# Five written-out instruction queues replaced by newly searched ones, in an eight-core macaron block (layer norms, gated feed-forwards, two attentions)

## The chip, the cores and the metric

The program runs on one Trainium2 chip (trn2), on all 8 cores. The batch of 32 sequences is split evenly, four sequences per core; every core runs the same program on its own four, and no core waits for another. The metric is the device time in microseconds (us) of the slowest core, the median of several runs.

## The reference, cut to what matters

The input is 32 x 256 tokens x 128 channels in float32. Six residual branches follow one another, each on a layer norm of the running value:

```python
x = x + 0.5 * gated_ffn(layernorm(x))          # A
x = x + attention_1_head(layernorm(x))         # B
x = x + 0.5 * gated_ffn(layernorm(x))          # C, the weights of A
x = x + 0.5 * ternary_linear(layernorm(x))     # D
x = x + attention_16_heads(layernorm(x))       # E
x = x + 0.5 * ternary_linear(layernorm(x))     # F, the weights of D

def gated_ffn(x):                              # x_prev: the token before
    r = sigmoid((mu_r * x + (1 - mu_r) * x_prev) @ W_r.T)
    k = (mu_k * x + (1 - mu_k) * x_prev) @ W_k.T
    return r * (square(relu(k)) @ W_v.T)

def attention_16_heads(x):                     # 16 heads of 64 channels
    q, k, v = split(x @ W_qkv + b_qkv)
    k = k + pos_enc
    return concat(softmax(q @ k.T / 8) @ v) @ W_out + b_out
```

## The kernel before, in words

A sequence (256 tokens, two tiles of 128) is called a chain here. Its four chains on a core are 0 to 3. The layers A to E of a chain are short steps spread over four engines: `stats` and `moments` (VectorE, `bn_stats` L521 and `bn_aggr` L526), `deviation` (GpSimd: variance plus eps L531, then the power -1/2, `rstd`, L533), `normalise` (VectorE, two `scalar_tensor_tensor` of 128x128 that write `xn`, L538), `turn` (TensorE transposes, L551), `turned` (ScalarE copy out of PSUM), then the matmuls of the layer. A token such as `B2.normalise` names layer, chain and step. In layer B, `maxima` (L726), `exp0`/`exp1` (ScalarE, L710), `share0`/`share1` (VectorE, L731 and L733) and `mix` (TensorE, L683) follow one another, and `bias` (GpSimd, L544) adds the bias row to x. The weights of the 16-head attention are split in a high and a low part, in six pieces: high by ScalarE (`setup.w1_hi`, L480), low by VectorE or GpSimd (`setup.w1_lo`, L487).

The 16-head attention (E) is cut in 32 pairs of heads, `n0` to `n31`, eight for each chain, in 16 quads `m0` to `m15`, two pairs each, and in `b0` to `b3`, what belongs to a whole chain (the values, and layer F). A pair goes through these steps: TensorE `keys` and `queries` (three matmuls each, L924 to L926); VectorE `sums` (`k_sum`, L1184) and `rest` (`q_lo`, L1174); ScalarE `split_keys` and `split_queries` (L1129, L1135); GpSimd `rest` (`k_lo`, L1244); SyncE `cross` and `place` (two DMAs each, L1276 and L1284), which move the halves into `qk_parts`; TensorE `max0` and `max1` (L941), each followed by a maximum on VectorE (`nm1`, L1170); `turn` (L953), `turned` (ScalarE, L1122), `scores0` and `scores1` (L967 and L968), `exp0` and `exp1` (ScalarE, L1114) and their sums on GpSimd (L1250). A quad goes through TensorE `den` (L1000) and `weigh` (L982), VectorE `turned`, `inverse`, `share`, `o0`, `o1` (L1192, L1196, L1200, L1207), TensorE `project` (L1025) and VectorE `add` (L1214).

The order of the work is written out token by token in the table `ORDER` (L47), one string for each engine, SyncE with its DMA queue included. Each engine works its string off in order; a step waits for its inputs, and everything behind it on that engine waits with it. Buffers are few: PSUM has eight banks, one for all keys (bank 1), one for all queries (bank 0), one for the maxima (bank 2), and one, bank 3, that the values, the quads' first results and layer F use in turn; so `n1.keys` waits for `n0.sums`, and `n1.queries` for VectorE's `n0.rest`. The token `warm.2` issues two transposes of the identity whose result nobody reads.

Two waits in the code matter below. The first maxima of a pair wait for both DMA steps of it, and `place` for both low parts:

```python
eng.wait_ge(crossed[t.at], 32 * (t.n // SLOTS + 1))   # max0, TensorE
eng.wait_ge(placed[t.at], 32 * (t.n // SLOTS + 1))
...
eng.wait_ge(q["q_lo_ready"], t.n + 1)                 # place, SyncE
eng.wait_ge(q["k_lo_ready"], t.n + 1)
```

Of the kernel before, what the change touches and what calls it, by code (L numbers as in the profile page):

```python
# [55 lines left out]
    E1.turn C3.gates C3.values n1.max0 n7.keys D2.turn n4.queries n1.max1 n0.turn b0.values2 n8.keys n0.scores0
    n5.queries n0.scores1 n2.max0 D2.project n1.turn n9.keys n6.queries n2.max1 n1.scores0 n1.scores1 b0.values3
    n3.max0 n2.turn n10.keys n7.queries n2.scores0 n3.max1 m0.weigh0 m0.weigh1 m0.den n4.max0 n3.turn n8.queries
    n2.scores1 n4.max1 n3.scores0 n11.keys n3.scores1 n5.max0 n4.turn E2.turn n9.queries n12.keys n5.max1
    n4.scores0 n4.scores1 m1.den m1.weigh0 m1.weigh1 n10.queries n6.max0 n5.turn m0.project D3.turn n6.max1  # L60
# [15 lines left out]
    n23.max1 n22.turn m9.den m9.weigh0 m9.weigh1 n22.scores0 n24.max0 n22.scores1 n28.queries n23.turn b3.values0
    n24.max1 m9.project n23.scores0 n25.max0 n23.scores1 n29.queries n30.keys n24.turn n25.max1 m10.den m10.weigh0
    m10.weigh1 n24.scores0 n26.max0 n24.scores1 b3.values1 n26.max1 n25.turn m10.project b1.project n27.max0
    n25.scores0 n30.queries n25.scores1 n27.max1 n26.turn m11.den m11.weigh0 m11.weigh1 n28.max0 n26.scores0
    n26.scores1 n31.keys b3.values2 n27.turn n28.max1 m11.project n27.scores0 n27.scores1 n29.max0 n31.queries  # L80
    n28.turn m12.den m12.weigh0 m12.weigh1 n28.scores0 n29.max1 n28.scores1 m12.project n29.turn n30.max0
    m13.weigh0 m13.den m13.weigh1 n30.max1 n29.scores0 n29.scores1 b3.values3 n30.turn n31.max0 m13.project
    n30.scores0 n30.scores1 n31.max1 m14.den m14.weigh0 n31.turn m14.weigh1 n31.scores0 n31.scores1 b2.turn
    m14.project m15.den m15.weigh0 m15.weigh1 b2.project m15.project b3.turn b3.project
    """,
# [1303 lines left out]
```

## Time and profile before

| | before |
|---|---|
| median of 3 runs | 214.31 us (214.09 to 214.51) |
| the profiled execution | 213.77 us, of it 212.1 us of span on its slowest core, 1.7 us around it |
| spans of the eight cores | 211.0 to 212.1 us |
| granted TensorE clock | 0.999 to 1.000 on every core |
| TensorE, matmuls | 202.0 us busy, 95% of the span, 1822 instructions |
| TensorE, weight loads | 169.4 us, 80% |
| VectorE | 156.8 us, 74%, 434 instructions |
| ScalarE | 125.5 us, 59%, 305 instructions |
| GpSimd | 105.4 us, 50%, 170 instructions |
| DMA | 29.63 MB, 140 GB/s on average |

How to read it: a matmul counts as busy until its modelled end, which lies well behind the start of the next one when they run back to back (a 128-column transpose begins 0.11 us after the one before it and is shown as 0.27 us long). So idle time shown for TensorE is shorter than the delay that a wait causes; the delay itself is the distance of two starts less their distance without a wait. A row of the timeline merges neighbours with the same line, so its length runs from the first start to the last end.

### The profile page before, as it was taken

The numbers are of one execution on the slowest core, as the hardware profiler recorded it, in microseconds if no ns is written. First come the engines' busy times: TensorE is split into PE (matmuls) and PEld (weight loads), VectorE is DVE, ScalarE is ACT, GpSimd is POOL, SyncE is SP. The second block draws the span as 40 slices with busy tenths as digits, with TensorE's granted clock in tenths as the row PEclk, the third lists the DMA queues.
The fourth block names the chain that finished last, engine by engine and source line by source line (L and its number), as shares of the span: only waits on it lengthen the run. The fifth ranks groups of instructions, "written<-read, shape, count | busy, mean of one in ns | idle before, by whom it ended". The sixth has DMA issues, their size and how long they took to land.

```text
span 212.1 us, 7032 instructions; the slowest of 8 cores (211.0 to 212.1 us)
## 1 busy us (share of the span) xinstructions
PE 202.0 (95%) x1822; PEld 169.4 (80%) x1822; DVE 156.8 (74%) x434; ACT 125.5 (59%) x305; POOL 105.4 (50%) x170
## 2 busy tenths in 40 slices
PE   5998899999899999999999999999999999999984
PEld 5787688787898787988797887979797897778653
DVE  4768898879799778868776876768857776766454
ACT  5556865565567764876557762855666655544531
POOL 7322615646837776575806584343674524553300
PEclk9999999999999999999999999999999999999999
DMA  3793000002999989989798836696977866460001
GB/s 83 203 288 88 2 0 2 5 0 59 211 238 214 231 180 226 223 184 209 168 216 196 209 90 144 165 223 134 227 166 181 211 131 148 126 151 0 3 3 49
DMA packets 18754, 29.63 MB, mean 140 GB/s; under 512 B 2698, under 2 KB 14492, under 8 KB 18588
## 3 DMA queue, kind: packets, MB, share of 16 engines
q1 hardware_dynamic: 18568, 29.12, 59.0%
q8 instruction: 16, 0.26, 0.6%
q14 instruction: 22, 0.18, 0.3%
q10 hardware_dynamic: 148, 0.07, 0.1%
HBM read 3.49 MB, written 0.52 MB: 19 GB/s over the span
## 4 chain that ended last, share of the span: by engine, by line
PE 77%; DMA 6%; DVE 5%; issue 5%; SPq 3%; ACT 2%; DVEq 1%; POOL 0%; ACTq 0%; POOLq 0%
PE bank L982 13%; PE bank L941 9%; PE bank L967 8%; PE bank L1025 7%; PE bank L968 7%; DMA alpha_b<-in_L_ffn_alpha 4%; PE bank L1000 3%; PE bank L924 3%; PE bank L925 3%; PE bank L926 3%; DMA qk_parts<-halves_of 3%; PE bank L953 2%; PE bank L683 2%; PE bank L672 2%; PE bank L690 2%
## 5 line engine op out<-in xcount | busy, mean ns | idle before, releaser
L1250 POOL TENSOR_TENSOR key_sums<-w_raw 128x256 f32<-128x256 f32 x62 | 44.5, 733 | 27.9 <-ACT w_raw L1114 25.0
L1170 DVE TENSOR_REDUCE nm<-bank 128x2 fp32r<-128x512 f32 x64 | 44.0, 687 | 18.8 <-PE bank L941 11.8
L1114 ACT ACTIVATE w_raw<-bank 128x512 f32<-128x512 f32 x64 | 37.0, 592 | 32.7 <-PE bank L968 31.8
L1244 POOL TENSOR_TENSOR halves_of<-k_sum,halves_of 128x256 fp32r<-128x256 f32 x32 | 23.4, 734 | 32.5 <-ACT halves_of L1129 32.3
L967 PE MATMUL bank<-qk_parts 128*128 128x256 f32 x128 | 33.8, 291 | 0.6 <-DVE x L642 0.3
L1122 ACT CAST qk_parts<-bank 1x256 fp32r<-1x256 f32 x64 | 23.2, 362 | 16.1 <-PE bank L953 14.6
L968 PE MATMUL bank<-qk_parts 128*128 128x256 f32 x128 | 32.5, 281 | 0.0
L982 PE MATMUL bank<-w_raw,v 128*32 128x256 f32 x512 | 31.7, 380 | 0.0
L941 PE MATMUL bank<-qk_parts 128*128 128x256 f32 x128 | 28.5, 304 | 0.7 <-DMA qk_parts<-halves_of 0.5
L967 PEld LDWEIGHTS bank<-qk_parts 128*128 128x128 f32 x128 | 24.1, 189 | 3.3 <-issue 3.0
L982 PEld LDWEIGHTS bank<-w_raw,v 128*32 128x32 f32 x512 | 17.1, 110 | 9.9 <-issue 0.2
L941 PEld LDWEIGHTS bank<-qk_parts 128*128 128x128 f32 x128 | 19.7, 189 | 6.6 <-issue 5.5
L968 PEld LDWEIGHTS bank<-qk_parts 128*128 128x128 f32 x128 | 24.3, 190 | 0.1
L924 PE MATMUL bank<-x_hi,w_hi 128*128 128x256 f32 x64 | 19.7, 307 | 0.0
L1135 ACT ACTIVATE halves_of<-bank,bqkv 128x256 fp32r<-128x256 f32 x32 | 15.0, 470 | 7.5 <-PE bank L926 7.4
L533 POOL TENSOR_TENSOR rstd<-var_eps,minus_half 128x2 f32<-128x2 f32 x23 | 16.9, 735 | 3.8 <-POOL var_eps L531 0.5
L531 POOL TENSOR_SCALAR var_eps<-moments 128x2 f32<-128x2 f32 x23 | 5.0, 220 | 26.9 <-DVE moments L526 26.7
L1025 PE MATMUL bank<-wout,o_T 128*128 128x128 f32 x128 | 17.2, 278 | 1.2 <-DVE o_T L1207 1.2
L925 PE MATMUL bank<-x_lo,w_hi 128*128 128x256 f32 x64 | 18.0, 282 | 0.0
L926 PE MATMUL bank<-x_hi,w_lo 128*128 128x256 f32 x64 | 18.0, 281 | 0.0
L1184 DVE SCALAR_TENSOR_TENSOR k_sum<-bank,bqkv,pos 128x256 f32<-128x256 f32 x32 | 15.1, 472 | 3.7 <-POOL halves_of L1244 2.0
L1174 DVE SCALAR_TENSOR_TENSOR halves_of<-bank,bqkv,halves_of 128x256 fp32r<-128x256 f32 x32 | 15.2, 474 | 3.5 <-ACT halves_of L1135 3.3
(156 smaller groups left out, 416.8 us busy)
## 6 DMA issues: line engine op xcount, KB each, us to landing
qk_parts<-halves_of SPq DMA_DIRECT2D x64, 256.0 KB, 3.9
qk_parts<-halves_of SPq DMA_DIRECT2D x64, 128.0 KB, 3.7
w_raw<-in_L_attn_W_qkv SPq DMA_DIRECT2D x1, 1536.0 KB, 11.8
x<-in_x SPq DMA_DIRECT2D x4, 128.0 KB, 3.9
wout<-in_L_attn_W_out SPq DMA_DIRECT2D x8, 64.0 KB
out<-x SPq DMA_DIRECT2D x4, 128.0 KB, 2.4
w_raw<-in_L_attn_w_qkv SPq DMA_DIRECT2D x1, 192.0 KB, 4.0
pos<-position_table SPq DMA_DIRECT2D x2, 64.0 KB
```

The lines of the kernel that those rows point to most:

```text
L924: eng.matmul(out, w1_hi[:, z, cols], x_hi[:, t.b, :], start=True, stop=False)
L925: eng.matmul(out, w1_hi[:, z, cols], x_lo[:, t.b, :], start=False, stop=False)
L926: eng.matmul(out, w1_lo[:, z, cols], x_hi[:, t.b, :], start=False, stop=True).then_inc(q["k_ready"] if z else q["q_ready"], 1)
L941: mm = eng.matmul(halves(MAX_BANK, S)[:, j, :], q_twice[:, par, t.at, j * P:(j + 1) * P], k_parts[:, par, t.at, :], start=True, stop=True)
L967: eng.matmul(out, k_parts[:, par, t.at, keys], q_twice[:, par, t.at, :], start=True, stop=False)
L968: mm = eng.matmul(out, k_ones[:, par, t.at, keys], q_rest[:, par, t.at, :], start=False, stop=True)
L982: mm = eng.matmul(o_bank(t, f)[tile_rows(g), :], v1[:, c, head, f * Q4:(f + 1) * Q4], p1[:, t.pairs[g // 2].exp_at, g % 2, c, :], start=(c ...
L1025: mm = eng.matmul(out_bank(t, j)[:, j, :], o_T[:, t.slot, f, j * P:(j + 1) * P], wout[:, f * QUADS + t.i, :], start=(f == 0), stop=(f == 1))
L1114: eng.activation(p1[:, t.exp_at, par, :, :], halves(S_BANK[par], S), ACT.Exp, scale=ATTN1_SCALE).then_inc(q["exp_ready"], 1)
L1170: eng.tensor_reduce(nm1[:, t.slot, :, M_ROW[par]], halves(MAX_BANK, S), AX_X, ALU.max, negate=True).then_inc(q["max_ready"], 1)
L1244: eng.tensor_tensor(k_lo[:, t.at], k_sum[:, t.slot, :], k_hi[:, t.at].bitcast(F32), ALU.subtract).then_inc(q["k_lo_ready"], 1)
L1250: eng.tensor_tensor(key_sums[:, t.n // 2 % 2, 2 * (t.n % 2) + par, :], p1[:, t.exp_at, par, 0, :], p1[:, t.exp_at, par, 1, :], ALU.add).th ...
```

## The change: what it does

The five strings of `ORDER` are replaced by others. No step is added or removed but one: TensorE's string has one more `warm.2` (behind `C2.turn`). No instruction, wait, buffer or tile outside the table changes; the table is one line longer, so every line number behind it is higher by one in the kernel after. The description of the change says that the tables of all queues were searched anew with a model in which normalisations and GpSimd instructions beside them share a port.

```diff
     pe="""
-    A0.turn warm.5 A0.keys A0.gates warm.2 A1.turn A0.values warm.2 setup.attn0_w A2.turn A1.keys warm.2 setup.tern_sum A1.gates
...
+    A0.turn warm.5 A0.keys A0.gates warm.2 setup.attn0_w A0.values A1.turn warm.2 A2.turn warm.2 setup.tern_sum A1.keys A2.keys
...
```

The rest of the table tells a reader little; these are the places that are spoken of below. A row here is one or more equal neighbours, `x2` is their number, and `bank7` and the like are PSUM banks.

First place, TensorE, the turn of B1 to B2 (`xn` is a normalised tile, L551 its transposes `turn`; L602 `A3.values`, L661 `queries`, L664 `values`, L494 `setup.bqkv`, L683 `B0.mix`, L672 `B1.scores`, L690 `B0.weigh`). Before:

```order
L661 MATMUL bank6<-xT,w_A 128x256
L664 MATMUL bank4<-wT,xT 128x128 x2
L602 MATMUL bank5<-wT,work 128x128 x2
L551 MATMUL bank7<-ident,xn 128x128 x2
L683 MATMUL bank0<-work 128x128 x4
L672 MATMUL bank6<-xT,work 128x256 x2
L661 MATMUL bank7<-xT,w_A 128x256
L494 MATMUL bank3<-ident,bqkv_rows 128x24
L690 MATMUL bank1<-work 128x256 x2
```

After:

```order
L603 MATMUL bank5<-wT,work 128x128 x2
L662 MATMUL bank6<-xT,w_A 128x256
L665 MATMUL bank4<-wT,xT 128x128 x2
L495 MATMUL bank3<-ident,bqkv_rows 128x24
L684 MATMUL bank0<-work 128x128 x4
L673 MATMUL bank6<-xT,work 128x256 x2
L552 MATMUL bank7<-ident,xn 128x128 x2
L691 MATMUL bank1<-work 128x256 x2
```

`B2.turn` (L551, then L552, into bank 7) stood ahead of `B0.mix` and stands behind `B1.scores` now, and the small transpose of the biases has moved ahead of `B0.mix`.

The same place on GpSimd (L531 and L533 are a `deviation`, L544 a `bias`, L487 a piece of `w1_lo`; the first row is `rstd` of B2). Before:

```order
L533 TENSOR_TENSOR rstd<-var_eps,minus_half 128x2
L544 TENSOR_TENSOR x<-x,bproj_b 128x256
L487 TENSOR_TENSOR w1_lo<-w1_raw,w1_hi 128x512
L531 TENSOR_SCALAR var_eps<-moments 128x2
L533 TENSOR_TENSOR rstd<-var_eps,minus_half 128x2
```

After:

```order
L534 TENSOR_TENSOR rstd<-var_eps,minus_half 128x2
L545 TENSOR_TENSOR x<-x,bproj_b 128x256 x3
L488 TENSOR_TENSOR w1_lo<-w1_raw,w1_hi 128x512
L532 TENSOR_SCALAR var_eps<-moments 128x2
L534 TENSOR_TENSOR rstd<-var_eps,minus_half 128x2
```

One `bias` stood between `B2.deviation` and the piece of the low weights; now all of `B0.bias`, `B1.bias` and `B2.bias` stand there.

Second place, VectorE, the first pair of the 16-head attention (L642 `C1.update`, L1184 `sums` of n0 and n1, L538 `C2.normalise`, L1174 `n0.rest`). Before:

```order
L642 TENSOR_TENSOR x<-x,work 128x256
L1184 SCALAR_TENSOR_TENSOR k_sum<-bank1,bqkv,pos 128x256
L538 SCALAR_TENSOR_TENSOR xn<-x,moments,rstd 128x128 x2
L1174 SCALAR_TENSOR_TENSOR halves_of<-bank0,bqkv,halves_of 128x256
L1184 SCALAR_TENSOR_TENSOR k_sum<-bank1,bqkv,pos 128x256
L738 TENSOR_TENSOR x<-x,bank5 128x256
```

After:

```order
L643 TENSOR_TENSOR x<-x,work 128x256
L1185 SCALAR_TENSOR_TENSOR k_sum<-bank1,bqkv,pos 128x256
L522 BN_STATS stats<-x 128x6 x2
L539 SCALAR_TENSOR_TENSOR xn<-x,moments,rstd 128x128 x2
L527 BN_AGGR moments<-stats 128x2 x2
L1185 SCALAR_TENSOR_TENSOR k_sum<-bank1,bqkv,pos 128x256
L1175 SCALAR_TENSOR_TENSOR halves_of<-bank0,bqkv,halves_of 128x256
```

`n0.rest` (L1174, then L1175) had `n0.sums` and `C2.normalise` ahead of it; now `D1.stats` (L522), `D1.moments` (L527) and `n1.sums` (L1185) stand ahead of it too.

Third place, VectorE, quad 11 (L1170 maxima of n27 and n28, L1174 `n30.rest`, L770 `b1.update`, L1192 `m11.turned`, L1196 `m11.inverse`, L1200 `m11.share`, L1207 `m11.o0` and `m11.o1`). Before:

```order
L1170 TENSOR_REDUCE nm1<-bank2 128x2 x2
L1174 SCALAR_TENSOR_TENSOR halves_of<-bank0,bqkv,halves_of 128x256
L770 SCALAR_TENSOR_TENSOR x<-bank3,rstd,x 128x128 x2
L1192 STREAM_TRANSPOSE den_turned<-bank7 128x256
L1196 RECIPROCAL inverse<-den_turned 128x8
L1170 TENSOR_REDUCE nm1<-bank2 128x2
L1200 STREAM_TRANSPOSE share1<-inverse 128x256
L1207 TENSOR_TENSOR o_T<-bank6,share1 128x256 x2
```

After:

```order
L1171 TENSOR_REDUCE nm1<-bank2 128x2 x2
L1193 STREAM_TRANSPOSE den_turned<-bank7 128x256
L1197 RECIPROCAL inverse<-den_turned 128x8
L1175 SCALAR_TENSOR_TENSOR halves_of<-bank0,bqkv,halves_of 128x256
L1201 STREAM_TRANSPOSE share1<-inverse 128x256
L1208 TENSOR_TENSOR o_T<-bank6,share1 128x256 x2
L1171 TENSOR_REDUCE nm1<-bank2 128x2
```

`b1.update` has gone from here (it stands behind `n31.rest` now), and `m11.turned` and `m11.inverse` stand ahead of `n30.rest`.

## Rows read from the trace of the kernel before

**Rows 1.** Busy time by stage; the first row names the columns
```profile
core 0: us, PE busy (x) PEld busy (x) DVE busy (x) ACT busy (x) POOL busy (x), PEclk, DMA share, GB/s
...
18.00:48.00 30.00, 28.31 (x176) 23.85 (x174) 25.44 (x85) 18.87 (x54) 14.14 (x23) 1.00 0.03 7
48.00:58.00 10.00, 9.47 (x62) 7.98 (x61) 8.38 (x32) 5.67 (x15) 7.04 (x14) 1.00 0.60 133
...
73.00:181.00 108.00, 107.89 (x1101) 90.41 (x1089) 80.51 (x191) 67.75 (x161) 59.29 (x89) 1.00 0.80 183
```

**Rows 2.** TensorE, 20.5 to 26.5 us: start, length, engine, line, idle
```profile
25.91 0.30 PE L551 MATMUL bank<-ident,xn 128*128 128x128 f32 x1 [0.75 <-DVE xn L538]
26.37 0.35 PE L683 MATMUL bank<-work 128*128 128x128 f32 x1 [0.16 <-DVE work L733]
```

**Rows 3.** VectorE, 23.5 to 26.6 us
```profile
23.73 2.02 DVE L538 SCALAR_TENSOR_TENSOR xn<-x,moments,rstd 128x128 f32<-128x128 f32 x2 [0.48 <-POOL rstd L533]
```

**Rows 4.** GpSimd, 22 to 26 us
```profile
23.60 0.73 POOL L544 TENSOR_TENSOR x<-x,bproj_b 128x256 f32<-128x256 f32 x1
24.29 1.32 POOL L487 TENSOR_TENSOR w_lo<-w_raw,w_hi 128x512 fp32r<-128x512 f32 x1
```

**Rows 5.** All engines, 12 to 19.3 us
```profile
12.21 0.60 PE L586 MATMUL bank<-xT,wT 128*128 128x256 f32 x2
...
13.08 0.38 PE L1297 MATMUL bank<-ident 128*128 128x128 f32 x2
13.12 0.29 DVE L433 TENSOR_REDUCE tern<-w_raw 128x1 f32<-128x128 f32 x1 [1.08 <-DMA alpha_b<-in_L_ffn_alpha]
...
18.17 0.61 DVE L538 SCALAR_TENSOR_TENSOR xn<-x,moments,rstd 128x128 f32<-128x128 f32 x2
...
18.67 0.56 PE L551 MATMUL bank<-ident,xn 128*128 128x128 f32 x2 [0.55 <-DVE xn L538]
```

**Rows 6.** VectorE, 26.6 to 35 us
```profile
26.60 1.29 DVE L487 TENSOR_TENSOR w_lo<-w_raw,w_hi 128x512 fp32r<-128x512 f32 x2
...
33.48 0.68 DVE L538 SCALAR_TENSOR_TENSOR xn<-x,moments,rstd 128x128 f32<-128x128 f32 x2 [0.69 <-POOL rstd L533]
```

**Rows 7.** VectorE, groups by shape, mean ns of one
```profile
L521 DVE BATCH_NORM_STATS2 stats<-x 128x6 f32<-128x128 f32 x40 | 9.7, 283 | 1.4 <-DMA x<-in_x 0.6
L526 DVE BATCH_NORM_AGGREGATE moments<-stats 128x2 f32<-128x6 f32 x48 | 7.8, 174 | 0.2
```

**Rows 8.** All engines, 50 to 58 us
```profile
50.12 0.48 DVE L1174 SCALAR_TENSOR_TENSOR halves_of<-bank,bqkv,halves_of 128x256 fp32r<-128x256 f32 x1
...
50.51 0.47 DVE L1184 SCALAR_TENSOR_TENSOR k_sum<-bank,bqkv,pos 128x256 f32<-128x256 f32 x1
...
51.75 1.12 SPq L1284 DMA_DIRECT2D qk_parts<-halves_of  x2
...
57.82 0.35 PE L941 MATMUL bank<-qk_parts 128*128 128x256 f32 x1 [0.53 <-DMA qk_parts<-halves_of]
```

**Rows 9.** All engines, 64.5 to 66.5 us
```profile
64.72 0.73 POOL L1244 TENSOR_TENSOR halves_of<-k_sum,halves_of 128x256 fp32r<-128x256 f32 x1
...
64.88 0.86 DVE L642 TENSOR_TENSOR x<-x,work 128x256 f32<-128x256 f32 x1
...
65.99 0.36 PE L967 MATMUL bank<-qk_parts 128*128 128x256 f32 x1 [0.31 <-DVE x L642]
```

**Rows 10.** All engines, 70.6 to 72 us
```profile
70.86 0.75 ACT L1122 CAST qk_parts<-bank 1x256 fp32r<-1x256 f32 x2 [0.64 <-PE bank L953]
...
71.75 0.36 PE L967 MATMUL bank<-qk_parts 128*128 128x256 f32 x1 [0.23 <-ACT qk_parts L1122]
```

**Rows 11.** All engines, 177.4 to 182 us
```profile
177.73 0.60 DVE L770 SCALAR_TENSOR_TENSOR x<-bank,rstd,x 128x128 f32<-128x128 f32 x2
...
178.25 0.44 DVE L1192 STREAM_TRANSPOSE den_turned<-bank 128x256 f32<-128x256 f32 x1
...
181.56 0.68 PE L1025 MATMUL bank<-wout,o_T 128*128 128x128 f32 x4 [0.47 <-DVE o_T L1207]
```

More of the change, by code:

```diff
@@ L56 @@
[L56 to L60, printed above, removed]
@@ L76 @@
[L76 to L80, printed above, removed]
@@ L81 @@
[L81 to L84, printed above, removed]
+    B3.values B2.mix D0.turn B3.scores D0.project C1.turn B2.weigh C1.keys C1.gates B3.mix E0.turn C1.values
@@ L124 @@
-    C3.moments D1.stats n2.sums D1.moments n1.rest C3.normalise n3.sums n2.rest D1.update n4.sums E1.stats
-    E1.moments n5.sums C2.branch n0.max0 E1.normalise n3.rest n0.max1 n6.sums C2.update E1.low n1.max0 D2.stats
-    D2.moments n7.sums n4.rest C3.branch C3.update n1.max1 D3.stats n8.sums n5.rest n2.max0 n9.sums D2.update
-    n2.max1 n6.rest D3.moments n3.max0 E2.stats n3.max1 E2.moments n10.sums n7.rest n4.max0 E2.normalise n8.rest
-    n4.max1 n11.sums m0.turned n5.max0 m0.inverse m0.share m0.o0 m0.o1 n9.rest E2.low m1.turned n5.max1 n12.sums
@@ L139 @@
-    n23.max1 m9.turned n27.rest n29.sums m9.inverse m9.share m9.o0 m9.o1 n24.max0 n24.max1 n28.rest m9.add
-    n25.max0 n25.max1 m10.turned n30.sums m10.inverse m10.share m10.o0 n26.max0 m10.o1 n26.max1 n29.rest m10.add
-    n27.max0 n27.max1 n30.rest b1.update m11.turned m11.inverse n28.max0 m11.share m11.o0 m11.o1 n28.max1 n31.sums
-    m11.add b2.finish n29.max0 m12.turned n31.rest m12.inverse m12.share m12.o0 m12.o1 n29.max1 m12.add n30.max0
+    B0.normalise A1.branch A1.update B1.stats B1.moments A2.branch A2.update B1.normalise B2.stats B0.maxima
@@ new lines @@
+    n0.rest B3.update n2.sums C3.stats C3.moments n1.rest n3.sums D1.update E1.stats E1.moments C3.normalise
+    n2.rest n4.sums n0.max0 C2.branch n5.sums C2.update n3.rest E1.normalise D2.stats D2.moments n0.max1 n6.sums
+    E1.low n1.max0 n4.rest n7.sums n1.max1 C3.branch C3.update n5.rest n2.max0 D3.stats n8.sums n2.max1 D2.update
+    n6.rest E2.stats E2.moments n3.max0 n3.max1 D3.moments E2.normalise n9.sums n7.rest n4.max0 n10.sums m0.turned
+    n4.max1 m0.inverse n11.sums n8.rest m0.share n5.max0 m0.o0 m0.o1 n5.max1 n9.rest m1.turned n12.sums m1.inverse
@@ new lines @@
+    n6.max0 n13.sums E2.low m0.add n10.rest n6.max1 n7.max0 m1.share m1.o0 m1.o1 n7.max1 n11.rest n14.sums n8.max0
+    D3.update n12.rest E3.stats n8.max1 E3.moments n15.sums m1.add n13.rest n9.max0 n9.max1 m2.turned m2.inverse
+    n10.max0 m2.share n14.rest n16.sums n10.max1 m2.o0 m2.o1 n11.max0 m3.turned m3.inverse n15.rest m3.share
+    n11.max1 n17.sums m4.turned n12.max0 n18.sums n16.rest m3.o0 m3.o1 n12.max1 n13.max0 m2.add n17.rest n19.sums
+    m4.inverse m4.share n13.max1 n14.max0 E3.normalise m4.o0 n14.max1 n20.sums m4.o1 n18.rest m3.add b0.finish
```

176 lines of the change are left out of this document (94 added, 82 removed).

## The prediction

> **What bounds the kernel now.** I read the busy time by stage first, then what ended TensorE's idle time, then the chain of waits, then the timelines around each wait. By stage [rows 1] the reader is to see that TensorE is the bound: it is busy for 107.89 of the 108 us from 73 to 181, for 28.31 of 30 from 18 to 48, and for 9.47 of 10 from 48 to 58. Since the change adds two transposes to TensorE and takes nothing from it, it can only gain where TensorE waits, and whatever it saves on another engine counts only there.
>
> A matmul's shown end lies late: a wait costs more than the idle time shown, by the part of the instruction in front that would have overlapped, about 0.16 us (0.27 shown against a distance of 0.11 between transposes, 0.28 against 0.12 for the 256-column ones). So I add 0.16 to each idle time. The delays ahead of TensorE's instructions that I use are then: `B0.turn` 0.55 + 0.16 = 0.71 [rows 5]; the second half of `B2.turn` 0.75 + 0.16 = 0.91 and `B0.mix` 0.16 + 0.16 = 0.32 [rows 2]; `n0.max0` 0.53 + 0.16 = 0.69 [rows 8]; `n0.scores1` 0.31 + 0.16 = 0.47 [rows 9]; `n2.scores0` 0.23 + 0.16 = 0.39 [rows 10]; `m11.project` 0.47 + 0.16 = 0.63 [rows 11]. Together 4.1 us, most of what can be won between the opening and the tail.
>
> The widest of them is the port. `B2.normalise` took 2.02 us for its two instructions [rows 3]; B0's took 0.61 [rows 5]. The first began at 23.73, inside `B0.bias` on GpSimd (23.60 to 24.33), the pair ended at 25.75, and the piece of low weights beside it ran from 24.29 to 25.61 [rows 4]: the second instruction ended about 0.15 us after it. So 1.41 us of waiting for GpSimd stood ahead of the two shares that release `B0.mix`.
>
> **The change part by part.** The whole is a re-ordering, so each term is what TensorE's delay becomes.
>
> *Opening.* TensorE's `tern_sum` needs VectorE's sum of the ternary weights, which waits for the last small load and runs at 13.12 [rows 5]. `A1.keys`, 12.21 to 13.08 until the next transposes [rows 5], 0.87 us, was done ahead of it and is now behind it. So TensorE idles there and has 0.87 more to do before `B0.turn`, where it waited 0.71 for `B0.normalise`; that step moves ahead of `A1.branch` on VectorE and is no longer the later of the two. Result: 0.87 - 0.71 = 0.16 later at most, less what the freed small waits give. I take +0.1; bounds 0 and +0.87 (if the 0.71 was no slack). `A1.stats`, moved ahead of the copy of the mixing factors, delays the first keys by up to 0.57 (two of 0.283, [rows 7]), but the load at 13.12 hides all of it: 0.
>
> *B stage.* The shares lose `B2.normalise` (2.02) ahead of them and get one piece of low weights, 1.29 / 2 = 0.65 [rows 6]. They can release `B0.mix` at 26.37 - 2.02 + 0.65 = 25.0. TensorE no longer has `B2.turn` ahead and has the bias transpose, so it is there at 24.99 + 0.11 = 25.1. That is 1.27 earlier; 0.22 of transposes is still owed and 0.11 is already paid: -1.16. I take -1.1; bounds -1.23 (both delays) and 0. Then the lead must be carried: `C0.normalise` waited 0.69 us for its `rstd` [rows 6], and in the new order GpSimd has two more biases and a piece of weights ahead of that deviation. I charge +0.2; bounds 0 and +0.69.
>
> *Start of the 16 heads.* `n0.max0` waits for `place`, issued from 51.75 on, landing just ahead of 57.82 [rows 8]. VectorE's `n0.rest` (ended at 50.60) gets `D1.stats`, `D1.moments` and `n1.sums` ahead: 2 x 0.283 + 2 x 0.174 + 0.47 = 1.38 us [rows 7, 8]. VectorE comes here about 0.9 earlier, so `n0.rest` ends at 50.60 - 0.9 + 1.38 = 51.1; SyncE was still busy with `cross` then and will have finished earlier, so `place` goes out 0.6 earlier at the most certain, and it no longer shares the queues with `n1.cross`, which now stands behind `n1.place`. Release of `n0.max0`: 57.2 at the latest of these, 56.2 if TensorE itself is last; I take 56.4. That is 1.4 earlier, with `n5.keys` (0.36, three starts of 0.12) not yet done: an advance of 1.06 against 0.8 carried in: -0.2; bounds -0.5 and +0.55. The added `warm.2` (0.22) lies in this stretch, in front of `n2.keys`, which waits for `n1.sums`: 0, or 0.22 if that wait is gone.
>
> *n0.scores1* waited for `C3.update`, 0.86 us long beside a low half of the keys on GpSimd (64.72 to 65.45) [rows 9]. TensorE gets here with `n8.keys`, `n2.max0`, `D2.project` and `n1.turn` more behind `n0.scores0`, while `C3.values` is later by one group only: -0.4 of 0.47; bounds -0.47 and 0. *n2.scores0* had 2 x 0.36 us of matmuls between it and `n2.turn`, too few for the two copies of 0.75 [rows 10]; now there are `n3.max0`, `n1.scores1` and one group, 0.24 + 0.48 + 0.36 = 1.08: -0.35 of 0.39. *m11.project* waited for a VectorE chain that began with `b1.update` at 177.73, ahead of `m11.turned` at 178.25 [rows 11]; `m11.turned` and `m11.inverse` now go first and `b1.update` (0.60) has left: -0.5 of 0.63. Nothing else waits for `b1.update` soon: its bank is next used by `b3.values2`, several steps later, and its store ends long before the last one.
>
> *Waits not there before.* The new order will have its own, which no row shows. Nearest rows: 0.11 us idle in 108 us of the steady part [rows 1] from below, and the 0.47 + 0.39 + 0.63 just counted from above. I take +0.45; bounds 0 and +1.5.
>
> Sum: 0.1 - 1.1 + 0.2 - 0.2 - 0.4 - 0.35 - 0.5 + 0.45 = -1.8 us. The profiled execution took 213.77, so 212.0 for its like; it lies 0.54 under the median of 214.31, which gives **212.5 us**.
>
> **A rule weighed.** Rows 3 and 4 show the wait ending with GpSimd's instruction. The Trainium skill, "SBUF — State Buffer", section "SBUF: two separate sides", says that whichever of a two-input VectorE instruction and a GpSimd instruction starts first holds the shared port pair for the whole instruction. The trace agrees (0.15 us behind GpSimd's end). By this rule the change does not abolish the wait: the order now puts three biases in a row, 0.73 us each [rows 4], next to `B2.normalise`.
>
> **The rivals.**
> *The port wait is only moved* (6%). `B2.normalise` waits for two biases, 1.46 us. `B2.turn` now has `B0.mix` and `B1.scores` between, some 1.8 us, which speaks against it; but B1's maxima stand behind it on VectorE. It gives back about 0.9: 213.4.
> *Won early, lost at the first pairs* (14%). The landing of `place` stays at 57.2 to 57.8 whatever TensorE does, so the B stage's 0.9 is waited away, and only the three later waits count, about -0.7: 213.6. For it: [rows 8]; against it: `place` is issued earlier and alone.
> *No effect* (9%). Every closed wait opens another of its size, as TensorE is bound: 214.3.
> *Slower through the opening* (11%). `A1.keys` is lost behind the load at 13.12 and the whole 0.87 stays, because VectorE's chain of ternary weights, not TensorE, limits the B stage, so that no lead arises from the new order of B0 to B2: 214.31 + 0.87 = 215.2. It decides if TensorE reaches `tern_sum` more than 0.71 us ahead of that load's sum and `B0.mix` still starts later than 26.4.
> *The forecast* (60%): 212.5, its own range 211.4 to 213.5.
>
> **How the numbers follow.** The lower bounds summed are -3.2 (211.1), the upper ones +3.6, for which all would have to fail together. A measurement here tells about 0.2%, 0.43 us, from no change. Slower: 11% and 1% of the last but one rival, 12%. Same: 9% and the upper edge of the second rival, 13%. Faster: 75%. The range leaves out one in ten on each side: 211.2 to 214.7.
>
> **What would show it.** Right: `B2.normalise` off the path and `B0.mix` starting near 25.1; `n0.max0` near 56.4; no idle time ahead of `n0.scores1`, `n2.scores0` and `m11.project`; 73 to 181 still full. Wrong: TensorE idle for over 1 us ahead of `tern_sum` and `B0.turn` later than 18.9; `B0.mix` later than 26; idle time over 1 us ahead of `n0.max0`; or new waits of more than 1.5 us in the steady part.

## The result, and the profile after

The kernel after took 213.20 us (median of 16 runs, 212.67 to 214.36), the kernel before 213.97 us on the same chip (16 runs, 213.45 to 214.51): a ratio of 0.9966, 95% interval 0.9953 to 0.9979. The medians differ by 0.77 us; 1.8 was forecast. On the chip of e1, e3, e4 and e5 most executions had a lower granted clock on one die or both and are left out, so that few of theirs count.

The page of after, its slowest core (core 3); all other rows below are of core 0 unless said:

```profile
span 211.5 us, 7037 instructions; the slowest of 8 cores (210.8 to 211.5 us)
PE 201.6 (95%) x1824; PEld 169.2 (80%) x1824; DVE 154.2 (73%) x434; ACT 124.9 (59%) x305; POOL 107.5 (51%) x170
PE 79%; DVE 6%; issue 5%; DMA 4%; SPq 2%; POOL 2%; DVEq 1%; ACT 1%; ACTq 0%; POOLq 0%
```

The same stretches as in [rows 1], and then one that is new, busy time by stage:

```profile
18.00:48.00 30.00, 28.81 (x182) 24.63 (x181) 24.64 (x88) 18.76 (x56) 17.08 (x25) 1.00 0.04 11
48.00:58.00 10.00, 10.00 (x69) 8.80 (x68) 9.04 (x32) 6.04 (x17) 7.00 (x12) 1.00 0.79 189
73.00:181.00 108.00, 107.28 (x1068) 90.07 (x1067) 79.03 (x186) 66.69 (x158) 56.74 (x83) 1.00 0.79 180
...
84.00:150.00 66.00, 65.52 (x650) 55.24 (x653) 49.12 (x117) 41.87 (x100) 34.18 (x50) 1.00 0.75 172
```

The early stretches are fuller, as meant: TensorE's 48 to 58 went from 9.47 to 10.00. But 73 to 181 fell from 107.89 to 107.28, and 84 to 150 from 65.97 to 65.52. (That 1068 matmuls lie in 73 to 181 against 1101 says nothing: all 1824 are in the trace, and the first quad's many short ones had been done by 73 us in after.) What TensorE waited for in after, in us, times and the longest in us:

```profile
PE bank L684 <- DVE work L734: 0.7, 1, 0.7
PE bank L1026 <- DVE o_T L1208: 0.7, 1, 0.7
...
PE bank L942 <- issue: 0.4, 2, 0.2
...
PE bank L968 <- ACT qk_parts L1123: 0.3, 1, 0.3
```

The waits of `B2.turn`, `n0.max0`, `n0.scores1`, `n2.scores0` and `m11.project` [rows 2, 8 to 11] have no row here (the L1026 that is left is `m15.project`, of the tail). New are `B3.mix` (L684) and `n7.scores0` (L968), and `max0` (L942) of n2 and n3 with idle time that no engine's result ended, "issue".

One core's trace tells too little for 0.7 us, so I took for each step of TensorE the median of its start over the eight cores, before minus after. Call it the lead. For the stretches in which the order differs I also compared the time at equal work done, which is what is meant below where a lead is given at a time of before. `B0.turn`, up to which all kernels with the new opening have the same order, comes at 17.35 to 17.77 us in the medians of their traces; so leads of different runs compare to about 0.2 us.

| | n0.keys | n0.max0 | m0.den | m4.weigh0 | m13.den | m15.project |
|---|---|---|---|---|---|---|
| start before, us | 47.10 | 56.58 | 73.48 | 110.97 | 189.75 | 205.26 |
| lead of after, us | 0.61 | 1.66 | 2.09 | 0.63 | 0.45 | 0.33 |

At equal work the lead was 1.75 us at 84 us, 0.65 at 110, 0.14 at 174, 0.54 at 181 and 0.33 at 200. So the early gain was there, some 1.75 us, and the pairs between 84 and 150 us gave nearly all of it back. The spans of the median core differ by 0.4 to 0.6 us over all compared runs (211.3 to 211.55 before, 210.95 after), those of the slowest core by 0.2 to 0.5 (211.75 to 212.05, and 211.55). The rest of the 0.77 lies outside the spans, where no row explains it.

### The profile page after: what moved, and what is told of

Read it like the earlier page. It is cut to its first block, busy times and chain, and to the rows that moved or that the text cites. A ratio compares the mean times of both kernels' runs of the same rounds, so it can differ in the third digit from the quotient of the medians.

```text
span 211.5 us, 7037 instructions; the slowest of 8 cores (210.8 to 211.5 us)
## 1 busy us (share of the span) xinstructions
PE 201.6 (95%) x1824; PEld 169.2 (80%) x1824; DVE 154.2 (73%) x434; ACT 124.9 (59%) x305; POOL 107.5 (51%) x170
## 4 chain that ended last, share of the span: by engine, by line
PE 79%; DVE 6%; issue 5%; DMA 4%; SPq 2%; POOL 2%; DVEq 1%; ACT 1%; ACTq 0%; POOLq 0%
PE bank L983 14%; PE bank L942 9%; PE bank L968 8%; PE bank L969 7%; PE bank L1026 7%; PE bank L925 4%; DMA alpha_b<-in_L_ffn_alpha 4%; PE bank L1001 4%; PE bank L926 3%; PE bank L927 3%; PE bank L954 2%; PE bank L1044 2%; PE bank L1045 2%; PE bank L1046 2%; PE bank L684 1%
## 5 line engine op out<-in xcount | busy, mean ns | idle before, releaser
L1115 ACT ACTIVATE w_raw<-bank 128x512 f32<-128x512 f32 x64 | 37.6, 595 | 36.2 <-PE bank L969 34.8
L968 PE MATMUL bank<-qk_parts 128*128 128x256 f32 x128 | 33.9, 290 | 0.4 <-ACT qk_parts L1123 0.3
L942 PE MATMUL bank<-qk_parts 128*128 128x256 f32 x128 | 28.9, 307 | 0.6 <-issue 0.2
L968 PEld LDWEIGHTS bank<-qk_parts 128*128 128x128 f32 x128 | 24.2, 189 | 2.3 <-issue 2.0
L942 PEld LDWEIGHTS bank<-qk_parts 128*128 128x128 f32 x128 | 19.5, 189 | 7.3 <-issue 6.6
L534 POOL TENSOR_TENSOR rstd<-var_eps,minus_half 128x2 f32<-128x2 f32 x23 | 17.9, 777 | 3.8 <-POOL var_eps L532 0.5
L925 PE MATMUL bank<-x_hi,w_hi 128*128 128x256 f32 x64 | 19.1, 299 | 0.0
L1026 PE MATMUL bank<-wout,o_T 128*128 128x128 f32 x128 | 17.2, 279 | 0.8 <-DVE o_T L1208 0.7
L1026 PEld LDWEIGHTS bank<-wout,o_T 128*128 128x128 f32 x128 | 15.5, 191 | 1.3 <-issue 1.2
L1175 DVE SCALAR_TENSOR_TENSOR halves_of<-bank,bqkv,halves_of 128x256 fp32r<-128x256 f32 x32 | 15.2, 474 | 1.7 <-ACT halves_of L1136 1.6
L1185 DVE SCALAR_TENSOR_TENSOR k_sum<-bank,bqkv,pos 128x256 f32<-128x256 f32 x32 | 15.2, 473 | 1.6 <-PE bank L927 1.5
```

The costliest lines, as they stand in the source:

```text
L925: eng.matmul(out, w1_hi[:, z, cols], x_hi[:, t.b, :], start=True, stop=False)
L942: mm = eng.matmul(halves(MAX_BANK, S)[:, j, :], q_twice[:, par, t.at, j * P:(j + 1) * P], k_parts[:, par, t.at, :], start=True, stop=True)
L968: eng.matmul(out, k_parts[:, par, t.at, keys], q_twice[:, par, t.at, :], start=True, stop=False)
L1026: mm = eng.matmul(out_bank(t, j)[:, j, :], o_T[:, t.slot, f, j * P:(j + 1) * P], wout[:, f * QUADS + t.i, :], start=(f == 0), stop=(f == 1))
L1115: eng.activation(p1[:, t.exp_at, par, :, :], halves(S_BANK[par], S), ACT.Exp, scale=ATTN1_SCALE).then_inc(q["exp_ready"], 1)
```

## Where the lead went: two theories

In the trace of after, TensorE, where pair 10's turn stands directly ahead of pair 11's `max0`:

```profile
100.52 0.28 PE L927 MATMUL bank<-x_hi,w_lo 128*128 128x256 f32 x1
100.64 0.28 PE L954 MATMUL bank<-ident_r,nm 128*66 128x128 f32 x2
100.90 0.47 PE L942 MATMUL bank<-qk_parts 128*128 128x256 f32 x2
101.30 0.64 PE L1001 MATMUL bank<-key_sums,ones 128*32 128x256 f32 x8
```

Elsewhere the next instruction starts 0.12 us behind the start of a turn (88.79 and 88.91 in the rows of e14); here `max0` starts 0.26 behind it, and no engine is named for the gap. `max0` of each pair has three semaphore waits in front of it in the code (`crossed`, `placed`, `max_ready`). In the trace their events on TensorE's queue stand at 100.577, 100.683 and 100.788, about 0.105 us apart, then the weights at 100.86. On cores 1 and 4, where this place takes 0.40 us, the three stand 0.106 apart as well, only all of them 0.14 later. This neighbourhood (a turn of a pair, then the `max0` of a later pair) is there 3 times in before's order and 7 times in after's, which also has `E2.turn` ahead of `n5.max0`, the eighth: 0.18, 0.46 and 0.28 us in before; 0.17 to 0.49, median 0.38, in after. (Turns of a whole chain that stand ahead of a `max0`, `b0` and `b1` in before and `C3` in after, are left out: they take 0.26, 0.24 and 0.14 us, and their own two transposes 0.22 elsewhere.) Only three of the eight, n8, n10 and n15, lie between 84 and 174 us; before has one there.

*Theory 1:* the semaphore waits in front of an instruction are worked off one by one, and only a long enough instruction ahead hides them. *Theory 2:* the pairs are bound by data of another engine or a transfer, and any lead is used up there.

## The experiments

All are re-orderings of the tables but three (e6, e7 and e11). Ratios are to before, on the same chip; after's is 0.9966. Each expectation names its own theories, and the line behind it speaks of those.

**e1.** After with the eight neighbours exchanged:

```diff
-... n17.keys n10.turn n11.max0 m3.den ...
+... n17.keys n11.max0 n10.turn m3.den ...
```

> The new tables with eight neighbours exchanged on TensorE: wherever a maxima turn (or E2.turn) stood directly ahead of the next pair's max0, max0 now goes first. Theory 1 (issue): TensorE's sequencer takes about 0.105 us for each of max0's three waits, and a turn of 0.12 us of matmul cannot cover them, so each such neighbourhood costs 0.25 us against 0.05 the other way round; eight of them: 8 x 0.2 = 1.6, a part of it waits for VectorE that stay, so 1.0 to 1.6 us below the new kernel, about 212.0 where before is 214.0 (ratio 0.990). Theory 2 (the lead of the early part is lost because the other engines or the DMA queue can't keep up in the steady part): the exchange changes nothing, ratio 0.9966 as for the new kernel.

Measured: ratio 0.996, 0.991 to 1.001, the profiled execution 212.23 us; lead at `m15.project` 1.15 us against 0.33. That is 0.8 us, less than the 1.0 to 1.6 of theory 1 and not the nothing of theory 2, though the interval of the times alone does not tell it. At equal work the lead falls by 1.1 us between 84 and 174 us (1.85 to 0.76) where after's falls by 1.6, and behind 181 us it holds where after's loses 0.2.

**e3.** The reverse on before: twelve places where a `max0` stood ahead of a turn were turned round.

```diff
-... n10.max0 n9.turn ...
+... n9.turn n10.max0 ...
```

> The kernel before with the opposite exchange: at the twelve places where a max0 stands directly ahead of the turn of an earlier pair, the turn goes first. Theory 1 (issue): each costs 0.2 us more, 12 x 0.2 = 2.4 us, ratio 1.011; TensorE's shown distance from turn to max0 is then about 0.3 to 0.4 at each. Theory 2 (pace of the other engines): turns are a little earlier, which helps ScalarE; same as before or 0.2 us faster, ratio 1.000.

Measured: 217.68 us, ratio 1.0151 (1.0119 to 1.0183), where theory 1 had 1.011; the median core ends 3.3 us later. TensorE at the same kind of place:

```profile
100.00 0.28 PE L969 MATMUL bank<-qk_parts 128*128 128x256 f32 x1
100.40 0.31 PE L954 MATMUL bank<-ident_r,nm 128*66 128x128 f32 x2
100.74 0.48 PE L942 MATMUL bank<-qk_parts 128*128 128x256 f32 x2
```

Turn to `max0` is 0.34 us, and 0.337 or 0.338 in 7 of the 15 places: one size, as a cost of issue has and a wait for data has not. But the turn itself is late too: 0.40 from the scores ahead of it, where matmuls follow each other at 0.12. It no longer has `max0` in front to cover its own wait for VectorE. So the experiment has two costs in it, and the size alone would not have proved theory 1.

**e6.** After with one semaphore for the two (no order changed). ScalarE's `turned` has the same two waits, and they become one too:

```diff
-                    eng.wait_ge(crossed[t.at], 32 * (t.n // SLOTS + 1))
-                    eng.wait_ge(placed[t.at], 32 * (t.n // SLOTS + 1))
+                    eng.wait_ge(moved[t.at], 64 * (t.n // SLOTS + 1))
```

> After, with one semaphore in place of two for the halves that SyncE moves and lays out (each of its four transfers adds 16 to it), so that max0 on TensorE has two waits ahead of it in place of three, in all 32 pairs. Theory 1 (waits are issued one by one, about 0.105 us apart, and the two short matmuls of a turn ahead cover only the first): the eight neighbours turn, max0 get shorter by about 0.1 us each, from a median of 0.37 to 0.27 us; 0.7 us less by the end, 212.5 us against 213.2 for after. Theory 2 (max0 waits there for the data itself, or the loss of 84 to 150 us is another engine's): the same distance of 0.37 us and no change, 213.2.

Measured: 212.18 us (211.88 to 212.74), ratio 0.9929 (0.9914 to 0.9943). The place shown above, now:

```profile
99.51 0.28 PE L926 MATMUL bank<-x_hi,w_lo 128*128 128x256 f32 x1
99.63 0.28 PE L952 MATMUL bank<-ident_r,nm 128*66 128x128 f32 x2
99.79 0.47 PE L940 MATMUL bank<-qk_parts 128*128 128x256 f32 x2
```

0.16 us instead of 0.26, the same data, one wait less. Over the eight places the distances add up to 1.89 us against 2.81. This shows what theory 1 says of the place: the order and the data are the same in both. Some places gain more than the 0.105 of one wait, `n2.turn` to `n3.max0` from 0.49 to 0.23; why, no row tells. But it is not what saves the loss: at 84 us the lead is already 0.7 above after's (2.42 against 1.74; 0.2 of it is the earlier opening of this run), and from there to the end it falls by 1.3, as after's by 1.4. The 0.4 us that e6 adds by 110 us is gone again by 181.

**e7.** Both, exchange and one semaphore.

> After with both: max0 ahead of the turn in the eight neighbours, and one semaphore for two. Theory 1: with max0 behind a long stage of another pair its waits are covered already, so that the merged wait adds little to the exchange alone: 212.2 to 212.5 us, no more than 0.2 below the exchange alone. Theory 2 (the waits cost wherever they stand): a further 0.7 or more, 211.6.

Measured: 212.10 us, ratio 0.9925 (0.9912 to 0.9937), the same as e6: as theory 1 has it, the second remedy adds nothing where the first has been taken. Yet the lead still falls, from 2.7 us at `m0.den` to 1.2 at `m15.project`. From 84 us to the end it falls by 0.9 here and by 0.7 in e1, where after loses 1.4. So of that loss 0.5 to 0.7 us is shown to be the cost of these places, and theory 1 is not the whole.

**e8.** After's tables up to about 80 us on every engine, before's order behind. The cut is behind `m1.den` on TensorE, `n10.split_keys` on ScalarE, `n5.max1` on VectorE, `n11.rest` on GpSimd and `n9.place` on SyncE. The first TensorE steps behind the cut:

```diff
 ... n4.scores1 m1.den
-m1.weigh0 m1.weigh1 n6.max0 n13.keys n5.turn n10.queries m0.project ...
+m1.weigh0 m1.weigh1 n10.queries n6.max0 n5.turn m0.project D3.turn ...
```

> The tables of after up to about 80 us on every engine (TensorE as far as m1.den), and everything behind that in before's order. At 84 us after was ahead of before by 1.7 us. Theory 1 (the lead is given back by after's own order behind 84 us): the lead is kept, 212.3 us (1.6 below before). Theory 2 (the pairs are bound by the pace of something that the order does not change, so that any lead is used up there): the lead shrinks as in after, 213.2 to 213.6.

Measured: **211.51 us** (211.36 to 211.68), ratio 0.9897 (0.9883 to 0.991). It beats both kernels. The lead is 2.08 us at `m2.den`, 2.12 at `m4.weigh0`, 2.15 at `m9.den`, 2.28 at `m15.project`: nothing is lost in 110 us. Theory 2 as a general statement falls: the loss belongs to after's own order behind 80 us. Which part of that order costs it, this run does not tell.

**e14.** What the other half is. TensorE in after, between pair 7's turn and pair 7's scores:

```profile
88.79 0.28 PE L954 MATMUL bank<-ident_r,nm 128*66 128x128 f32 x2
88.91 1.10 PE L1026 MATMUL bank<-wout,o_T 128*128 128x128 f32 x8
89.77 0.48 PE L942 MATMUL bank<-qk_parts 128*128 128x256 f32 x2
90.56 0.36 PE L968 MATMUL bank<-qk_parts 128*128 128x256 f32 x1 [0.30 <-ACT qk_parts L1123]
```

and ScalarE, which makes the turned rows:

```profile
89.16 0.47 ACT L1136 ACTIVATE halves_of<-bank,bqkv 128x256 fp32r<-128x256 f32 x1 [0.44 <-PE bank L927]
89.66 0.75 ACT L1123 CAST qk_parts<-bank 1x256 fp32r<-1x256 f32 x2
```

The scores wait 0.30 us for two casts that stood behind another pair's halves. Before had `n15.keys` (0.35 us) in between; e14 puts it back:

```diff
-... n7.turn m1.project n8.max1 n7.scores0 n7.scores1 n15.keys ...
+... n7.turn n15.keys m1.project n8.max1 n7.scores0 n7.scores1 ...
```

> After with n15.keys back between n7.turn and m1.project on TensorE (in after it stands behind n7.scores1), and nothing else. Theory 1: n7.scores0 waits at 90.5 us for the row that ScalarE casts behind n12.split_queries, and the 0.35 us of n15.keys cover that: its 0.54 us start to start become 0.2, the lead at 100 us is 0.3 larger, the end 0.1 to 0.3 earlier, 212.9 to 213.1. Theory 2 (the lead is used up at the neighbours behind anyway): 213.2.

Measured: 213.45 us, ratio 0.997 (0.9953 to 0.9987). The idle time ahead of `n7.scores0` is gone, but `n8.turn` now waits instead:

```profile
91.63 0.28 PE L927 MATMUL bank<-x_hi,w_lo 128*128 128x256 f32 x1
92.03 0.31 PE L954 MATMUL bank<-ident_r,nm 128*66 128x128 f32 x2
```

`n8.max1` had become later by `n15.keys` (89.77 to 90.09), its maximum on VectorE with it, and the turn needs that. It starts 0.28 us later than it could, 0.64 behind the start of `n13.queries` instead of 0.36. `m2.den` and all behind it start as in after (94.78 and 94.76). Theory 2 holds at this place.

**e2.** Before with its own three neighbours exchanged.

> Before, with max0 ahead of the turn in its own three neighbours (n10/n11, n29/n30, n30/n31). Theory 1: they cost 0.06, 0.34 and 0.16 us over the 0.12 that two short matmuls take, so 0.3 to 0.5 us less, 213.4 to 213.6, ratio 0.998. Theory 2: no change, 214.0.

Measured: 213.54 us, ratio 0.9986 (0.9971 to 1.0001): unclear. `n11.max0` came 0.22 us earlier against its neighbours and `m3.den` with it, and then:

```profile
104.29 0.64 PE L1001 MATMUL bank<-key_sums,ones 128*32 128x256 f32 x8 [0.17 <-POOL key_sums L1251]
```

`m4.den` was 0.36 us later against its neighbours, so that the gain was gone 2 us further on. Not every uncovered wait is worth taking out: here GpSimd was the next.

**e11.** e8 with the exchange (six places) and one semaphore.

> The tables of after up to 80 us with before's order behind (211.5 us), with the one semaphore for two and with max0 ahead of the turn in the six neighbours that this order has in the pairs. Theory 1: each of the neighbours gives 0.1 to 0.25 us where the wait is the last one, three of them were there in before: 210.9 to 211.3 us, and the lead over before at m15.project grows from 2.3 to 2.6 to 3.0. Theory 2 (the rest of before's order is bound elsewhere): 211.5.

Measured: 211.42 us, ratio 0.989 (0.9871 to 0.991), no faster than e8. The lead over before was 2.96 us at `m0.den`, 0.5 more than e8's, and 2.18 at `m4.weigh0`; it went at `m4.den` (0.35) and at `n14.turn` (0.24). In this order theory 2 held for the lead beyond some 2.3 us.

**e12 and e4.** Only the new opening: after's tables up to `n0.keys`. e4 left one time, 213.97 us; e12 is the same kernel again.

> New tables up to n0.keys (layers A to E of the chains that stand ahead of it), the tables before from there on. The traces show n0.keys 0.61 us earlier (medians of eight cores) with the new opening. Theory 1 (issue): what follows has the old neighbourhoods, so the 0.6 us is kept, except for what n0's DMAs take of it at n0.max0: ratio 0.997 to 0.998. Theory 2 (pace): the lead is given back by the steady part whatever its order, ratio 1.000.

> The kernel of e4 again, for an interval: after's tables up to n0.keys, before's behind. After's lead there was 0.6 us in the median core (1.1 before B3.mix's wait). Theory 1 (a lead is kept as long as the order behind it has no new waits): 0.6 to 0.7 less at every later point, and 0.5 to 0.8 at the end, 213.2 to 213.5. Theory 2 (the pairs of before absorb a lead of their opening, since their own engines are late): 0 to 0.2 less, 213.8 to 214.

Measured (e12): 213.60 us, ratio 0.9993 (0.998 to 1.0006). The lead was 0.59 us at `n0.keys`, 0.93 at `n0.max0`, and -0.14 at `m0.den`. TensorE's `E1.turn`:

```profile
58.24 0.30 PE L552 MATMUL bank<-ident,xn 128*128 128x128 f32 x1 [0.28 <-DVE xn L539]
...
59.00 0.30 PE L552 MATMUL bank<-ident,xn 128*128 128x128 f32 x1 [0.46 <-DVE xn L539]
```

In before's order the normalisation of E1 is not ready for an early TensorE, and the whole lead is waited away. A gain in the opening alone is worth nothing here.

**e15.** Only the first pairs: before's up to `n0.keys`, after's to 80 us, before's behind.

> Before's tables up to n0.keys, after's from there to about 80 us, before's behind: the new order of the first pairs alone, without the new opening. Theory 1 (the opening's lead of 0.6 us at n0.keys and the first pairs' 1.5 add up): 1.4 to 1.6 below before, 212.4 to 212.6 us, with the lead constant behind 80 us. Theory 2 (the first pairs in the new order are as fast from before's opening, since there they wait for nothing it makes late): 2.0 below, 211.9. Theory 3 (they gain nothing without it): 213.9.

Measured: 212.58 us, ratio 0.9933 (0.9913 to 0.9953), lead 1.46 us at `m0.den` and 1.42 at `m15.project`. Set beside e8's 2.28, the opening adds 0.85, to about 0.2, once the first pairs are in the new order. Theory 1.

**e5.** The new tables from `n0.keys` on, before's opening (four times of it count, and no lead was read).

> The tables before up to n0.keys, the new ones from there on. Theory 1 (issue): the new order of the pairs wins 1.1 us up to 70 us (n0.max0, n0.scores1, n2.scores0) and 0.4 at m11.project and loses 1.6 between 84 and 150 us by its neighbourhoods: 0.0 to +0.3 us, ratio 1.000 to 1.0015. Theory 2 (pace): it loses nothing of its own, so with no lead to lose it is 0.4 us or more faster than before, ratio 0.998.

Measured: ratio 1.0004 (0.9978 to 1.0029). Beside e15 it says the same as e8 beside after: the part behind 80 us costs what the first pairs win, about 1.4 us.

**e10.** The wait of `B3.mix`. VectorE, GpSimd and TensorE in after, in order of time:

```profile
39.21 0.69 DVE L488 TENSOR_TENSOR w_lo<-w_raw,w_hi 128x512 fp32r<-128x512 f32 x1
...
39.29 1.17 POOL L534 TENSOR_TENSOR rstd<-var_eps,minus_half 128x2 f32<-128x2 f32 x1
40.43 0.72 POOL L545 TENSOR_TENSOR x<-x,btern_b 128x256 f32<-128x256 f32 x1
...
41.32 0.61 DVE L771 SCALAR_TENSOR_TENSOR x<-bank,rstd,x 128x128 f32<-128x128 f32 x2 [0.63 <-POOL x L545]
...
43.43 1.15 PE L684 MATMUL bank<-work 128*128 128x128 f32 x8 [0.73 <-DVE work L734]
```

`D0`'s `rstd`, two columns wide, took 1.17 us. It began 0.08 us behind the start of VectorE's `w1_lo5`, and the chain from it leads through `D0.bias`, `D0.update` and the shares to `B3.mix`. e10 moves that one step:

```diff
-... C1.normalise setup.w1_lo5 setup.bout B3.maxima D0.update E0.stats E0.moments B3.share0 B3.share1 ...
+... C1.normalise setup.bout B3.maxima D0.update E0.stats E0.moments B3.share0 B3.share1 setup.w1_lo5 ...
```

> After, with VectorE's w1_lo5 behind B3.share1 instead of ahead of B3.maxima, and nothing else. In after, D0.deviation's second instruction on GpSimd took 1.17 us beside it (0.71 where VectorE works on statistics), and D0.bias, D0.update and the 0.9 us wait of B3.mix stand behind that. Theory 1 (the shared port stretched it): that instruction takes 0.7 to 0.8 us, B3.mix waits 0.4 to 0.5 instead of 0.9, n0.keys begins 0.3 to 0.5 us earlier, and what is left of it at the end is 0 to 0.4: 212.8 to 213.2. Theory 2 (the instruction is long for another reason, or the maxima and D0.bias behind collide instead): 1.1 us or more again, B3.mix where it was, 213.2 to 213.4.

Measured: 212.64 us, ratio 0.9942 (0.9927 to 0.9958), the lead at `m15.project` 0.80 against 0.33.

```profile
39.80 0.71 POOL L534 TENSOR_TENSOR rstd<-var_eps,minus_half 128x2 f32<-128x2 f32 x1
40.48 0.73 POOL L545 TENSOR_TENSOR x<-x,btern_b 128x256 f32<-128x256 f32 x1
...
43.49 1.15 PE L684 MATMUL bank<-work 128*128 128x128 f32 x8 [0.27 <-DVE work L734]
```

1.17 became 0.71 us, and the wait of `B3.mix` shrank by the same 0.46. The stretching goes in both directions: GpSimd's small instruction took longer beside VectorE's, as VectorE's normalisation did beside GpSimd's [rows 3, 4].

**e9.** The other way to free `B3.mix`: its shares ahead of `D0.update` and `E0`'s statistics.

> After, with B3.share0 and share1 ahead of D0.update, E0.stats and E0.moments on VectorE. In after B3.mix waited 0.90 us at 43.4 us behind D0.update, which waited for D0.bias on GpSimd, late by a stretched D0.deviation. Theory 1 (B3.mix's wait is that one alone): it is under 0.2 us, n0.keys begins 0.6 to 0.9 us earlier, and of this 0.2 to 0.8 us is left at n0.max0; the end is 0.1 to 0.6 us earlier, 212.6 to 213.1. Theory 2 (the wait only moves: E0's normalisation, now later by two shares, makes E0.turn late): B3.mix early, but n0.max0 where it was, 213.2.

Measured: 215.16 us, ratio 1.0068 (1.0053 to 1.0084), worse than both theories had it. `B3.mix` came on time, `E0.turn` behind it waited about 2.1 us: its chain (`D0.update`, statistics, `rstd` on GpSimd, normalisation) was the longer one, and I had put 1.0 us of shares in front of it. The wait at `B3.mix` had hidden that.

**e13.** e8 with `w1_lo5` moved as in e10.

> The kernel of e8 (after's tables up to 80 us, before's behind) with w1_lo5 behind B3.share1 on VectorE as in e10. Theory 1 (what the collision of D0.deviation costs is kept where the order behind adds no waits): 0.25 to 0.5 us less than e8's 211.5, that is 211.0 to 211.3, and the lead over before at m15.project is 2.5 to 2.8 us instead of 2.28. Theory 2 (before's order behind 80 us has waits of its own that bound it at this lead, as e11's 0.5 us were used up at m4.den and n14.turn): 211.4 to 211.6.

Measured: 211.44 us, ratio 0.9886 (0.9866 to 0.9906), no different from e8; the lead at `m15.project` is 2.32 against 2.28. By its time that is theory 2. But the lead was 2.30 at 84 us, so nothing was lost behind it as in e11; e13 had little to keep. e8, e11 and e13 cannot be told apart.

**e16.** e8 with `m11.turned` and `m11.inverse` first and `b1.update` behind `m11.o1` on VectorE:

```diff
-... n27.max1 n30.rest b1.update m11.turned m11.inverse n28.max0 m11.share m11.o0 m11.o1 n28.max1 ...
+... n27.max1 m11.turned m11.inverse n30.rest n28.max0 m11.share m11.o0 m11.o1 b1.update n28.max1 ...
```

> The kernel of e8 with VectorE's m11.turned and m11.inverse ahead of n30.rest and b1.update behind m11.o1, as the changed tables have it in effect. Theory 1 (my term for m11.project, 0.5 of 0.63, holds by itself): the wait of 0.47 us ahead of m11.project goes, the lead over before grows from 2.15 at m9.den to about 2.6 at m12.den, and the end is 0.4 to 0.5 earlier: 211.0 to 211.1 us against 211.5 for e8. Theory 2 (the time is lost again at the next VectorE result, since its instructions only trade places): 211.4 to 211.6, and a new wait before m12.den.

Measured: 212.79 us, ratio 0.9951 (0.9935 to 0.9968), a loss of 1.3 against e8. TensorE's waits:

```profile
PE bank L1044 <- DVE x L771: 1.7, 1, 1.7
```

`b3.values2` writes the bank that `b1.update` reads, and in before's order it stands ahead of `m11.project`; after's tables had moved both. The expectation named neither. Nor did the kernel test the term cleanly: `m11.share` stayed behind `n28.max0`, and `o_T` came at 177.52 (in e13, whose order is e8's there, at 177.58), so `m11.project`'s own wait went only because TensorE was late.

## Why the prediction was right in its direction and wrong in its size

*Opening, +0.1.* Measured 0. `tern_sum` ran at 12.53 in the median core instead of 13.29, but without the idle time that I had reckoned with:

```profile
12.10 0.38 PE L1298 MATMUL bank<-ident 128*128 128x128 f32 x2
12.48 0.35 PE L423 MATMUL bank<-tern,ones 128*128 128x1 f32 x2
12.70 0.68 PE L587 MATMUL bank<-xT,wT 128*128 128x256 f32 x2
```

The load that VectorE waited for until 13.12 [rows 5] was late on the profiled core only. So was `B0.turn`: 18.67 there, 17.55 to 17.70 on the seven other cores, and 17.63 in the median before and after. Both numbers of this term, 0.87 and 0.71, came from an outlier; they cancelled, which is luck. In after the same load was late on one core, core 3, the slowest: VectorE went on at 12.87, `tern_sum` had the idle time of the term, and `B0.turn` came at 18.41:

```profile
13.31 0.35 PE L423 MATMUL bank<-tern,ones 128*128 128x1 f32 x2 [0.89 <-DVE tern L434]
```

That is 5.5 us behind VectorE's start in both kernels (13.12 and 18.67 in before): the idle time came as reckoned, and the net was 0 there too, not 0.16.

*B stage, -1.1.* Right. Lead 0.95 us at `B0.mix`, 1.04 at `C0.turn`; the absolute 25.1 was off (24.29 on this core), since it stood on the same late start. VectorE and GpSimd in after:

```profile
24.14 1.49 DVE L539 SCALAR_TENSOR_TENSOR xn<-x,moments,rstd 128x128 f32<-128x128 f32 x2
```

```profile
24.00 1.48 POOL L545 TENSOR_TENSOR x<-x,bproj_b 128x256 f32<-128x256 f32 x2
```

`B2.normalise` was still stretched beside two biases, 1.49 us against 0.61 for B0's [rows 5]: the port wait was not abolished, as the rule weighed there said, but nothing of TensorE hung on it any more. The rival that priced it at 0.9 us did not come about.

*Carry, +0.2.* Too small. The lead was 1.60 us at 42 us and 0.61 at `n0.keys`: `B3.mix` waited 0.9 us in a place where before waited for nothing. With what had been won meanwhile the term is +0.43. It is a port collision that I did not look for, in a row of the new order.

*Start of the heads, -0.2.* Too small the other way: at equal work the lead grew by 0.7 us, from 0.61 to 1.30 at 57.3 us, and `n0.max0` started at 54.88, not at 56.4. `place` went out at 50.02 instead of 51.75 [rows 8], 1.7 us earlier; I had allowed 0.6. SyncE's queue in after:

```profile
48.35 1.38 SPq L1277 DMA_DIRECT2D qk_parts<-halves_of  x2
50.02 2.85 SPq L1285 DMA_DIRECT2D qk_parts<-halves_of  x4
```

*n0.scores1, -0.4.* The number came out, the mechanism did not. The lead grew by 0.45 us, from 1.30 at 57.3 to 1.75 at 63.3, but in before's median core `n0.scores1` starts only at 65.11, and across it the lead fell, to 1.60 at 66.5. Its wait is gone; `n2.max0`, now ahead of it, got one:

```profile
63.22 0.47 PE L942 MATMUL bank<-qk_parts 128*128 128x256 f32 x2 [0.21 <-issue]
```

The 0.45 us ahead of it is in no term. Part of it is `E1.turn`, which in three of before's eight cores waited for its normalisation (core 3 shown) and in none of after's:

```profile
59.43 0.30 PE L551 MATMUL bank<-ident,xn 128*128 128x128 f32 x1 [0.41 <-DVE xn L538]
```

*n2.scores0, -0.35.* Its wait is gone, but the lead ended where it was (1.60 at 66.5 us, 1.22 at 69.7, 1.72 at 72): one of the costly neighbours, `n2.turn` with `n3.max0` (0.49 us), stands just ahead of it. The next, `E2.turn` with `n5.max0` (0.44), follows at 75.5. *m11.project, -0.5.* The lead went from 0.14 to 0.54 us: 0.4, right.

*Waits not there before, +0.45.* This is the step that failed. Its bounds were 0 and +1.5; measured were +1.6 between 84 and 174 us, and +0.2 behind 181 (and `n2.max0` and `n3.max0` ahead of 84, counted above). I had set it from idle time (0.11 us in 108), as if a new order could only add what shows as idle. A part of it, 0.5 us between 84 and 174 and 0.2 behind 181 by e1, was of a kind that the profile of before had three times in sight, `max0` behind a turn, and that can be counted in the order before anything runs: 8 places against 3. In what it describes, a lead won early and lost again, the result is nearest to the second rival (213.6, which is 0.7 below its before), but the loss lay behind 84 us and not at the first pairs.

The sum of the measured stretches: 0 - 1.0 (B stage) + 0.4 (carry) - 0.7 (to 57 us) - 0.45 (to 63 us) + 0.15 (to 66 us) - 0.15 (to 84 us) + 1.6 - 0.4 (`m11.project`) + 0.2 = -0.35 us, as the median core's lead of 0.33 at `m15.project`.

What stays open: e1 accounts for 0.7 of the 1.8 us lost behind 84 us. The larger rest is small excesses at `n7.scores0` (0.35 us over before), `m8.project` behind `b1.turn` (0.56 us where two transposes take 0.22), `n12.max0` behind `n10.scores1` (0.23), `n9.scores0` behind `n10.max1` (0.22) and others; e14 shows for the first that it does not come back when the one wait is taken away, and e6 that time saved by 110 us can be used up by 181. Which engine sets the pace there was not settled. Nor was where the rest of the measured 0.77 us lies, of which the median core's spans show 0.4 to 0.6.
